# A complex measurement of three real products in place of four, with the sum of the two matrices on GpSimd

**Profile.** How to read it: one execution, slowest core, us unless ns; L and a number is a source line. 1 busy time by engine, 2 the same in 40 slices (tenths; PEclk the granted TensorE clock), 3 DMA queues, 4 the chain that set the end, 5 groups by cost and what they waited for, 6 DMA issues and landing times.

```text
span 416.1 us, 5246 instructions; the slowest of 8 cores (409.9 to 416.1 us)
## 1 busy us (share of the span) xinstructions
PE 389.4 (94%) x2197; PEld 318.1 (76%) x2197; DVE 291.8 (70%) x275; ACT 271.2 (65%) x293; POOL 19.6 (5%) x23
## 2 busy tenths in 40 slices
PE   2889799899998999998999799999999999999997
PEld 1556467687786877877888688788887899999986
DVE  2487468778977789697646686557799478979330
ACT  4465555899668997777844895387596776353123
POOL 3003500000000000000000000021000000000000
PEclk9999999899998999999999999999999999999999
DMA  7999999999999999999599931053203347991000
GB/s 202 322 334 315 309 335 328 334 326 322 335 341 330 332 332 325 340 325 339 176 265 332 338 120 45 14 191 102 102 2 101 115 189 254 329 337 42 0 2 1
DMA packets 14665, 95.50 MB, mean 230 GB/s; under 512 B 1767, under 2 KB 1800, under 8 KB 3496
## 3 DMA queue, kind: packets, MB, share of 16 engines
q1 hardware_dynamic: 14354, 94.90, 69.3%
q0 software_dynamic: 288, 0.27, 0.4%
HBM read 95.09 MB, written 0.08 MB: 229 GB/s over the span
## 4 chain that ended last, share of the span: by engine, by line
PE 53%; DMA 22%; ACT 14%; DVE 8%; issue 1%; SPq 1%
DMA raw<-w_stream 22%; ACT w_hi L364 9%; PE ps L961 5%; PE ps L962 5%; PE ps L963 5%; DVE w_lo L635 5%; PE ps L1008 5%; PE ps L967 5%; PE ps L968 4%; PE ps L969 4%; PE ps L1185 3%; PE ps L983 3%; PE ps L1003 3%; PE ps L1005 3%; ACT h L389 3%; DVE m_lo L710 3%
## 5 line engine op out<-in xcount | busy, mean ns | idle before, releaser
L635 DVE TENSOR_TENSOR w_lo<-raw,w_hi 128x2048 fp32r<-128x2048 f32 x79 | 180.2, 2290 | 58.9 <-ACT w_hi L364 58.6
L364 ACT ACTIVATE w_hi<-raw 128x2048 fp32r<-128x2048 f32 x79 | 151.7, 1926 | 65.8 <-DMA raw<-w_stream 65.5
L1008 PE MATMUL ps<-w_lo,x_hi 128*128 128x512 f32 x124 | 36.1, 414 | 5.0 <-DVE w_lo L635 4.7
L1003 PE MATMUL ps<-w_hi,x_hi 128*128 128x512 f32 x124 | 35.6, 410 | 3.9 <-ACT w_hi L364 3.9
L1008 PE MATMUL ps<-w_lo,h_hi 128*128 128x512 f32 x128 | 35.4, 398 | 2.6 <-DVE w_lo L635 2.6
L1003 PE MATMUL ps<-w_hi,h_hi 128*128 128x512 f32 x128 | 35.4, 399 | 0.0
L1005 PE MATMUL ps<-w_hi,h_lo 128*128 128x512 f32 x128 | 34.7, 394 | 0.0
L1008 PEld LDWEIGHTS ps<-w_lo,x_hi 128*128 128x128 f32 x124 | 21.8, 189 | 16.2 <-DVE w_lo L635 12.7
L1005 PE MATMUL ps<-w_hi,x_lo 128*128 128x512 f32 x124 | 33.6, 393 | 0.0
L1003 PEld LDWEIGHTS ps<-w_hi,x_hi 128*128 128x128 f32 x124 | 22.8, 192 | 13.2 <-ACT w_hi L364 7.7
L1008 PEld LDWEIGHTS ps<-w_lo,h_hi 128*128 128x128 f32 x128 | 23.3, 188 | 9.5 <-DVE w_lo L635 5.0
(11 more groups left out here) (177 smaller groups left out, 611.3 us busy)
## 6 DMA issues: line engine op xcount, KB each, us to landing
raw<-w_stream SPq DMA_DIRECT2D x79, 1024.0 KB, 12.0
head_top_x<-w_stream SPq DMA_DIRECT2D x4, 1024.0 KB, 10.3
head_meas<-w_stream SPq DMA_DIRECT2D x2, 1024.0 KB, 10.1
x_raw<-xT SPq DMA_DIRECT2D x4, 256.0 KB, 11.7
raw<-w_stream SPq DMA_DIRECT2D x4, 256.0 KB, 6.8
head_x<-xT SPq DMA_DIRECT2D x1, 1024.0 KB, 7.8
head_post<-w_stream SPq DMA_DIRECT2D x1, 1024.0 KB, 13.1
head_top_z<-w_stream SPq DMA_DIRECT2D x1, 1024.0 KB, 11.7
```

The source lines that it names most:

```text
L364: act.activation(w_hi[:, s % RING, :], raw[:, s % RING, :], ACT.Identity).then_inc(hi_done, 1)
L635: dve.tensor_tensor(w_lo[:, s % RING, :], raw[:, s % RING, :], w_hi[:, s % RING, :].bitcast(F32), ALU.subtract).then_inc(lo_done, 1)
L1003: pe.matmul(ps[:, base + j, :], hi[:, k, :], wh[:, j * BANK:(j + 1) * BANK], start=k == 0, stop=False)
L1008: last = pe.matmul(ps[:, base + j, :], hi[:, k, :], wl[:, j * BANK:(j + 1) * BANK], start=False, stop=False)
```

**Old kernel.**

| | before |
|---|---|
| median of 3 runs | 419.18 us (417.39 to 432.3) |
| the profiled execution: its time, span of its slowest core | 417.86 us, 416.1 us |
| spans of the eight cores | 409.9 to 416.1 us |
| granted TensorE clock of the cores | 0.992 to 1.000 |
| TensorE busy | 389.4 us (94%) |
| VectorE busy | 291.8 us (70%) |
| ScalarE busy | 271.2 us (65%) |
| GpSimd busy | 19.6 us (5%) |
| HBM read | 95.09 MB |

**Reference program.**

```python
sup_r = jnp.einsum('bijd,bjd->bd', f, R)
sup_i = jnp.einsum('bijd,bjd->bd', f, I)
norm = jnp.sqrt(jnp.sum(sup_r ** 2 + sup_i ** 2, axis=-1, keepdims=True) + 1e-08)
sup_r = sup_r / norm
sup_i = sup_i / norm
mr = sup_r @ meas_Mr.T - sup_i @ meas_Mi.T      # 512 -> 512
mi = sup_r @ meas_Mi.T + sup_i @ meas_Mr.T
amp = jnp.sqrt(mr ** 2 + mi ** 2)
out = gelu(_ln(amp @ post_W.T + post_b, post_g, post_be))
...
h = jnp.concatenate([out, r_x], axis=1)         # 512 + 2048 columns
h = jnp.maximum(h @ W_top1 + b_top1, 0.0)
h = jnp.maximum(h @ W_top2 + b_top2, 0.0)
y = h @ W_top3
```

**Change tried.** With M the measuring matrix and s the features, it forms A = (Mr + Mi) sr, B = Mi (sr + si) and C = Mr (sr - si); the real part is A - B, the imaginary part A - C. GpSimd adds the two matrices once (128 x 2048) and forms sum and difference of the features of half 0; VectorE forms those of half 1. ScalarE no longer writes a negated copy of the imaginary features. It copies A from PSUM to SBUF, VectorE subtracts (`combine_measured`), and ScalarE then squares from SBUF. A takes the PSUM bank of the summed states of half 0. The blocks of x are set otherwise: 0 to 3 ahead of the first measurement, 4 to 7 behind it, 8 ahead of the second, 9 and 10 ahead of `post`, 11 within it, 12 to 14 behind it; before it was 0 ahead of the first, 1 to 7 behind it, 8 and 9 ahead of the second, 10 within `post`, 11 to 14 behind it.

```diff
+        m_sum = at_kb("m_sum", 177, [P, WIDE])
+        meas_real = at_kb("meas_real", 185, [P, DK, P])
+        m_sum_done, f_both = sem("m_sum_done"), [sem(f"f_both{c}") for c in range(HALVES)]
...
         Q_BANK = {0: (0, 1, 2, 3), 1: (0, 2, 0, 2)}
         K_BANK = {0: (0, 1, 2, 3), 1: (1, 3, 1, 3)}
 
+
         B_SUM, B_MEAS, B_NORM, B_TOP1, B_POST, B_Z, B_TOP2, B_TOP3 = 4, 6, 0, 1, 3, 4, 5, 6
-        RE, IM, NEG = range(3)
+        B_REAL = B_SUM
+        RE, PLUS, MINUS = range(3)
 
         with nc.Block() as block:
             @block.sync
...
 
                 nc.gpsimd.memset(ones[:, :], 1.0).then_inc(ones_set, 1)
                 nc.gpsimd.memset(spare, 1.0).then_inc(spare_set, 1)
+                for i in range(2):
+                    pool.wait_ge(head_in["meas", i], 16)
+                pool.wait_ge(ready, INT)
+                nc.gpsimd.tensor_tensor(m_sum[:, :], head_w["meas", 0][:, :], head_w["meas", 1][:, :],
+                                        ALU.add).then_inc(m_sum_done, 1)
+                pool.wait_ge(f_done, 1)
+                nc.gpsimd.tensor_tensor(f[0][:, MINUS, :, :], f[0][:, RE, :, :], f[0][:, PLUS, :, :],
+                                        ALU.subtract).then_inc(f_both[0], 1)
+                pool.wait_ge(f_both[0], 1)
+                nc.gpsimd.tensor_tensor(f[0][:, PLUS, :, :], f[0][:, RE, :, :], f[0][:, PLUS, :, :],
+                                        ALU.add).then_inc(f_both[0], 1)
                 pool.wait_ge(f_sq_done, 1)
                 nc.gpsimd.tensor_tensor(sq_part[0][:, :, :], f_sq[0][:, 0:HK, :], f_sq[0][:, HK:2 * HK, :],
                                         ALU.add).then_inc(sq_step[0], 1)
...
 
                     act.wait_ge(summed, c + 1)
                     both = ps[:, B_SUM + c, :].rearrange("p (k b) -> p k b", b=P)
-                    act.activation(f[c][:, RE:NEG, :, :].rearrange("p r k b -> p (r k) b"), both,
+                    act.activation(f[c][:, RE:MINUS, :, :].rearrange("p r k b -> p (r k) b"), both,
                                    ACT.Identity).then_inc(f_done, 1)
-                    act.activation(f[c][:, NEG, :, :], both[:, HK:2 * HK, :], ACT.Identity, scale=-1.0).then_inc(f_done, 1)
                     act.activation(f_sq[c][:, :, :], both, ACT.Square).then_inc(f_sq_done, 1)
 
 
...
                 act.activation(spare[:, 0:1], spare[:, 1:2], ACT.Sqrt).then_inc(spare_set, 1)
 
                 keep_features(1)
+                act.wait_ge(real_measured, 1)
+                act.activation(meas_real[:, :, :].rearrange("p k b -> p (k b)"), ps[:, B_REAL, :],
+                               ACT.Copy).then_inc(real_kept, 1)
                 for b in range(2):
-                    act.wait_ge(measured, b + 1)
-                    act.activation(meas_sq[:, b, :, :, :].rearrange("p r k b -> p (r k b)"), ps[:, B_MEAS + b, :],
-                                   ACT.Square).then_inc(meas_squared, 1)
+                    act.wait_ge(meas_combined, b + 1)
+                    act.activation(meas_sq[:, b, :, :, :], meas_sq[:, b, :, :, :], ACT.Square).then_inc(meas_squared, 1)
                     act.wait_ge(amp_step, 2 * b + 2)
                     act.activation(amp[:, 2 * b:2 * b + 2, :], meas_sq[:, b, 0, :, :], ACT.Sqrt).then_inc(amp_done, 1)
                 act.wait_ge(stat_step, 9)
...
                     dve.wait_ge(free, t + m)
                     dve.tensor_tensor(unit[:, c, some, :, :], z[:, c, some, :, :],
                                       by.unsqueeze(2).broadcast_to([P, m, 2, HALF]), ALU.mult).then_inc(units, m)
+
+                def combine_measured(b):
+
+                    real = meas_real[:, 2 * b:2 * b + 2, :].rearrange("p k b -> p (k b)").unsqueeze(1).broadcast_to(
+                        [P, 2, 2 * P])
+                    dve.wait_ge(real_kept, 1)
+                    dve.wait_ge(measured, b + 1)
+                    dve.tensor_tensor(meas_sq[:, b, :, :, :].rearrange("p r k b -> p r (k b)"), real,
+                                      ps[:, B_MEAS + b, :].rearrange("p (r x) -> p r x", r=2),
+                                      ALU.subtract).then_inc(meas_combined, 1)
 
                 def compare(c, n):
 
...
                 weigh(1, NT - 1, NT - 1)
                 apply(1, NT - 1)
 
+                dve.wait_ge(f_done, HALVES)
+                dve.tensor_tensor(f[1][:, MINUS, :, :], f[1][:, RE, :, :], f[1][:, PLUS, :, :],
+                                  ALU.subtract).then_inc(f_both[1], 1)
+                dve.wait_ge(f_both[1], 1)
+                dve.tensor_tensor(f[1][:, PLUS, :, :], f[1][:, RE, :, :], f[1][:, PLUS, :, :],
+                                  ALU.add).then_inc(f_both[1], 1)
                 dve.wait_ge(f_sq_done, HALVES)
                 dve.tensor_tensor(sq_part[1][:, :, :], f_sq[1][:, 0:HK, :], f_sq[1][:, HK:2 * HK, :],
                                   ALU.add).then_inc(sq_step[1], 1)
                 dve.wait_ge(sq_step[1], 1)
                 dve.tensor_tensor(sq_part[1][:, 0, :], sq_part[1][:, 0, :], sq_part[1][:, 1, :],
                                   ALU.add).then_inc(sq_step[1], 1)
+                combine_measured(0)
                 dve.wait_ge(norm_sum, 1)
                 dve.tensor_scalar(norm[:, 0, :], ps[:, B_NORM, 0:P], EPS, None, ALU.add).then_inc(norm_step, 1)
                 dve.wait_ge(norm_step, 1)
...
                     dve.wait_ge(norm_step, 2)
                     dve.tensor_tensor(real, real, norm[:, 1, :].unsqueeze(1).broadcast_to([P, 2, P]),
                                       ALU.mult).then_inc(amp_step, 1)
+                    if b == 0:
+                        combine_measured(1)
                 statistics(2, [B_POST], (posted, 1))
                 dve.wait_ge(std_done, 3)
                 dve.reciprocal(rstd[:, 2:3], dev[:, 2:3]).then_inc(rstd_done, 1)
...
                     return pe.matmul(ps[:, B_NORM, 0:P], ones[:, :], sq_part[c][:, 0, :], start=c == 0,
                                      stop=c == HALVES - 1)
 
+                def measure_real(c):
+
+                    if c == 0:
+                        pe.wait_ge(m_sum_done, 1)
+                        pe.wait_ge(f_sq_done, 1)
+                    pe.wait_ge(f_done, c + 1)
+                    for mt in range(DK):
+                        for kt in range(HK):
+                            col = (HK * c + kt) * D + mt * P
+                            last = pe.matmul(ps[:, B_REAL, mt * P:(mt + 1) * P], m_sum[:, col:col + P], f[c][:, RE, kt, :],
+                                             start=c == 0 and mt == 0 and kt == 0,
+                                             stop=c == HALVES - 1 and mt == DK - 1 and kt == HK - 1)
+                    return last
+
                 def measure(c, b):
 
-                    re_w, im_w = head_w["meas", 0], head_w["meas", 1]
-                    for part, w_real, w_imag in ((RE, re_w, im_w), (NEG, im_w, None), (IM, None, re_w)):
-                        pe.wait_ge(f_done, 2 * c + (1 if part == RE else 2))
-                        for r, w in ((0, w_real), (1, w_imag)):
-                            if w is None:
-                                continue
-                            for mt in range(2):
-                                for kt in range(HK):
-                                    col = (HK * c + kt) * D + (2 * b + mt) * P
-                                    at_col = (2 * r + mt) * P
-                                    last = pe.matmul(ps[:, B_MEAS + b, at_col:at_col + P], w[:, col:col + P],
-                                                     f[c][:, part, kt, :],
-                                                     start=c == 0 and part == RE and r == 0 and mt == 0 and kt == 0,
-                                                     stop=c == HALVES - 1 and part == IM and mt == 1 and kt == HK - 1)
+                    for r, (part, w) in enumerate(((PLUS, head_w["meas", 1]), (MINUS, head_w["meas", 0]))):
+                        pe.wait_ge(f_both[c], 2)
+                        for mt in range(2):
+                            for kt in range(HK):
+                                col = (HK * c + kt) * D + (2 * b + mt) * P
+                                at_col = (2 * r + mt) * P
+                                last = pe.matmul(ps[:, B_MEAS + b, at_col:at_col + P], w[:, col:col + P],
+                                                 f[c][:, part, kt, :], start=c == 0 and r == 0 and mt == 0 and kt == 0,
+                                                 stop=c == HALVES - 1 and r == 1 and mt == 1 and kt == HK - 1)
                     return last
 
 
...
 
                 for n in range(NT):
                     sum_states(0, n)
-                top_x(0)
+                top_x(0, 1, 2, 3)
                 for i in range(2):
                     pe.wait_ge(head_in["meas", i], 16)
+                measure_real(0)
                 measure(0, 0)
                 measure(0, 1)
                 pe.wait_ge(ones_set, 1)
```

(14 more changed lines are left out.)

**Estimate beforehand.** TensorE was taken as the bound. The gain was 3.1 us with VectorE undisturbed, 0.5 if VectorE lost 2.6; between them about 1.3 us was expected from about 418.2 us, giving 416.9 us, range 414.5 to 419.0.

**Outcome.** The edit cost 0.73% of the run time.

The changed kernel took 421.51 us in the median of 15 runs (418.79 to 438.14), the kernel before 419.39 us in 15 runs beside it (415.65 to 433.6). The ratio is 1.0073 with a 95% interval of 1.0047 to 1.0099: slower by about 3 us, where 1.3 us of gain was forecast.

A forecast was written before the change was run, and what follows sets the result against it.

The forecast's parts named there:

- 5.1 us of GpSimd beside VectorE: While VectorE compares the second half: GpSimd's sum over 2048 columns, 3.7 us, and two over 256, 1.5 us, together 5.1.
- about half of the overlap was lost: VectorE beside GpSimd's sums in the second half: 5.1 us more overlap would cost VectorE 2.6 us, leaving 0.5 us gain.
- 20.5 were forecast: Start of the second half's measurement on TensorE, near 390.9 us with VectorE losing 2.6 us; before the change 390.49.
- the strongest way to slower: Second half: GpSimd's 5.1 us stop VectorE completely, second measurement starts at 393.4, end near 420.2 us; no separate chance given.
- TensorE would wait for the second half's states: Ahead of the second measurement: the first 1.8 us saved only bring TensorE sooner, at 385.1, to states ending at 386.82.
- 0.93 us less: Behind the second measurement's start: 1.82 us of products go, one block more of x comes, net 0.93 us gain.
- The new steps on ScalarE and VectorE: Behind the measurement: the added steps on these two engines were to hide under the blocks of x.
- The gain of 3.1 us: Whole change, if GpSimd did not disturb VectorE: second measurement starts near 388.3 in place of 390.49, plus net 0.93 us.
- the two added short sums: GpSimd's two sums over 256 columns, while VectorE compares the second half: estimated at 1.5 us.

**Why the prediction was wrong.**

The change was forecast to bring 1.3 us and cost about 3 us; the time of 421.51 us lies above the range of 414.5 to 419.0. The last stage below runs from the first turning of the summed states to the copy of y; its second measurement, that of the second half of the features, needs the states that VectorE weighs beside it.

- **Main cause.** GpSimd's sum of the two matrices, 128 x 2048, holds VectorE almost wholly for its 4.79 us. VectorE's next product, 512 columns with both operands in SBUF, took 4.9 us on every core in place of 0.69. With that sum left out, the last stage took 41.7 us, where the changed kernel took 45.8 (47.4 to 48.2 on five cores); with that sum alone put into the kernel before, the kernel became 0.52% slower (interval 0.39% to 0.65%), with the same product at 4.9 us. The product began 0.44 us behind GpSimd's sum and ended 0.56 us behind its end. The Trainium skill, SBUF — State Buffer, section "Who interferes with whom", says that a VectorE instruction with two inputs in SBUF and a GpSimd instruction that reads SBUF exclude each other, and that the later one waits until the earlier has ended. The trace agrees with the order and the length of the wait; no run here varied what GpSimd reads.
- **The step that failed** was the size of this term: of 5.1 us of GpSimd beside VectorE "about half of the overlap was lost", so 2.6 us. VectorE lost 4.94 us (its last state ended 21.35 us into the stage in place of 16.41): 4.21 in the one product, and the rest net in the products beside the short sums. The half was read from two short GpSimd instructions of 0.73 and 0.52 us as if it were a rate. It was none: VectorE's product of 512 columns there took 0.92 us (0.43 where GpSimd is idle) because it had begun within GpSimd's sum of 0.73 us; it ended 0.28 us behind the end of that sum. In these rows an instruction that begins while the other engine's runs waits for the end of that one, so beside one long sum VectorE's next product loses nearly the whole of it. The second measurement therefore started 22.80 us into the stage where the clock stayed; 20.5 were forecast (390.9 less the stage's start at 370.41).
- **The warning that was left outside the range.** That GpSimd would stop VectorE completely was named as the strongest way to slower, with a second measurement at 23.0 (393.4 less 370.41) and an end near 420.2 us, but the range ended at 419.0. The mechanism was the right one; that 23.0 is so near to 22.80 is in part luck, as the long sum took 4.79 us in place of the estimated 3.7, and the short ones cost VectorE less than their time.
- **A cost that the sum did not have.** It was forecast that TensorE would wait for the second half's states, but no price was put on what such waits do to its clock. On five of eight cores the granted clock fell to 0.50, that is 1.2 GHz, behind those waits (on the slowest core, behind a stretch in which TensorE was busy for 1.31 of 3.60 us), and the stage took 1.6 to 2.4 us more than on the other three. With these waits filled by repeated products the clock stayed at 1.00 on all eight cores and the stage took 45.8 us on each.
- **What held.** Behind the start of the second measurement 0.93 us less was forecast, for a quarter fewer products and one more block of x; it was 0.88 us less (23.00 for 23.88) where the clock stayed. The new steps on ScalarE and VectorE hid as forecast: from there to the copy of y TensorE waited 0.56 us in either kernel. The gain of 3.1 us "with VectorE undisturbed" was not tested, as no run left VectorE undisturbed. Without the long sum the gain was 2.1 us, and GpSimd's short sums still delayed VectorE's last state by 0.84 us (17.25 for 16.41), in the instructions that run beside them. So for the two added short sums, 1.5 us by estimate, the half came out near.
- **The sum of it**, where the clock stays: wherever TensorE has to wait, the second measurement starts 1.44 to 1.45 us after VectorE's last state; before, it started 3.5 us after it, as TensorE still had work. So 4.94 us of VectorE become 2.88 us of the second measurement. Behind it 0.88 us are saved, which leaves 2.00 us more: the long sum turned a gain of 2.1 us into a loss of 2.0. The clock adds 1.2 us in the mean of the eight cores of the profiled execution, and the 3.2 us together are close to what the ratio of 1.0073 tells.

Not settled is why the clock fell on five cores and not on three, though VectorE ended its last state within 0.02 us of the same point of the stage on all eight.

**What to carry to other kernels.**

Work given to GpSimd is not free because GpSimd idles: if it reads SBUF beside VectorE, count up to its whole duration as lost to VectorE, the more so the longer a single instruction is, and ask what waits for VectorE in that stretch. Here the same sum cost VectorE's chain less when VectorE did it itself (2.28 us for it, against a hold of 4.21). Work taken from TensorE ahead of a wait only lengthens that wait, and a longer wait can cost TensorE its clock as well.

**What was not expected of the hardware.**

- GpSimd's sum over 2048 columns took 4.79 us, where 3.7 had been estimated from its short ones; VectorE's took 2.28. The Trainium skill, GPSIMD Engine Reference, section "Engine selection", puts GpSimd at about half of VectorE's speed for work with two inputs. These rows agree.
- The hold works both ways: with the long sum moved to VectorE, a GpSimd sum of 256 columns that takes 0.73 us without any long sum took 1.62 us, as it began while VectorE's sum still ran; that one kept its 2.28 us.
- At the granted clock of 0.50, the eight records of a block of x (one of the 16 parts of the top layer that need only x) took 1.92 us in place of 1.06 at 1.00.
